# Running the unit 1 products of the first column groups at the start of each projection

## The diff under test

The units of the first `lead` column groups (9 for w12, qkv; 5 for w3, wo) with i = 1 are run first, back to back; their "a" weight blocks are loaded for that alone (as "e") and once more for unit 7. Their results go to DRAM through two buffers in turn and are read back into ZB1 before unit 6 of their group. In `build_x` the x blocks are taken in the order 0, 2, 3, 4; T1 = block 2 - block 0 and the weight sums of the first unit 5 come before blocks 3 and 4 are normalized (x blocks: 3 is the half of D, 4 that of C). The buffer for block B is now 2 instead of 1.

```diff
+LEAD = {"w12A": 9, "w3A": 5, "qkv": 9, "wo": 5, "w12C": 9, "w3C": 5}
+XBLOCK = ((0, (0, 0)), (2, (0, 1)), (3, (1, 1)), (4, (1, 0)))
...
+        for j in range(p.lead):
+            u = Unit()
+            u.i, u.j, u.g = 1, j, 0
+            p.units.append(u)
         for j in range(p.J):
-            if j == 0:
-                order = (1, 5, 7, 6, 4)
-            else:
-                order = (5, 1, 7, 6, 4)
-            for i in order:
+            for i in (5, 7, 6, 4) if j < p.lead else (5, 1, 7, 6, 4):
...
+        for j in range(p.lead):
+            p.loads.append(("e", j))
         for j in range(p.J):
-            for b in (("a", third, "d") if j == 0 else (third, "d", "a") if not p.again
-                      else (third, "a", "d")):
+            for b in (third, "d", "a") if not p.again else (third, "a", "d"):
                 p.loads.append((b, j))
...
-                        for k, (kh, T) in ((0, (0, 0)), (1, (0, 1)), (3, (1, 1)), (4, (1, 0))):
+                        for k, (kh, T) in XBLOCK:
+                            if k == 4:
+                                for _ in range(2 if q else 0):
+                                    raw_load(g, n)
+                                    n += 1
                             g.dma_start(out=block4(k), in_=src[kh, T]).then_inc(xg[k], 16)
...
                             sy.wait_ge(aev, v.ev1)
-                            sy.dma_start(out=p1d[p.name][v.j], in_=zb[ZB1][:, :]
-                                         ).then_inc(zst[ZB1], 16)
+                            sy.dma_start(out=p1d[p.name][v.j], in_=zb[v.zb][:, :]
+                                         ).then_inc(zst[v.zb], 16)
+                            if p.ln and v.g == 0 and v.j == p.lead - 5:
+                                sy.wait_ge(dX, p.dxD)
+                                sy.dma_start(out=xn[p.name][1, 1], in_=block4(3)
+                                             ).then_inc(xst[0], 16)
+                            if p.ln and v.g == 0 and v.j == p.lead - 3:
+                                sy.wait_ge(dX, p.dxC)
+                                sy.dma_start(out=xn[p.name][1, 0], in_=block4(4)
+                                             ).then_inc(xst[1], 16)
+                        if v is not None and v.i == 5 and v.j < p.lead:
+                            if v.j:
+                                sy.wait_ge(zst[ZB1], 16 * p.st4[v.j - 1])
...
+                            sy.dma_start(out=zb[ZB1][:, :], in_=p1d[p.name][v.j]
+                                         ).then_inc(zld[ZB1], 16)
...
+                if p.ln:
+                    norm(0, 0, p.dxA)
+                    norm(2, 1, p.dxB)
+                    v.wait_ge(dX, p.dxB)
                 else:
-                    v.wait_ge(xl[1], 16 * p.xl[1])
+                    v.wait_ge(xl[0], 16 * p.xl[0])
+                    v.wait_ge(xl[2], 16 * p.xl[2])
+                v.tensor_sub(block4(1), block4(2), block4(0)).then_inc(dX, 1)
+                sub_blocks(v, 1, p.dxT1r)
+                weights(v, p, p.at[(5, 0)])
+                if p.ln:
+                    norm(3, 1, p.dxD)
+                    v.wait_ge(dX, p.dxD)
+                else:
                     v.wait_ge(xl[3], 16 * p.xl[3])
-                    v.wait_ge(xl[0], 16 * p.xl[0])
-                    v.wait_ge(xl[4], 16 * p.xl[4])
-                v.tensor_sub(block4(2), block4(3), block4(1)).then_inc(dX, 1)
+                v.tensor_sub(block4(2), block4(3), block4(2)).then_inc(dX, 1)
+                if p.ln:
+                    norm(4, 0, p.dxC)
+                    v.wait_ge(xst[0], 16 * p.nxst)
                 v.wait_ge(dX, p.dxT3r)
-                v.tensor_sub(block4(1), block4(1), block4(0)).then_inc(dX, 1)
-                sub_blocks(v, 1, p.dxT1r)
-                if p.ln:
-                    v.wait_ge(xst[0], 16 * p.nxst)
-                    v.wait_ge(xst[1], 16 * p.nxst)
                 v.tensor_add(block4(3), block4(2), block4(0)).then_inc(dX, 1)
                 sub_blocks(v, 2, p.dxT2r)
...
-                    if q == 0:
-                        build_x(v, p, q)
-                        weights(v, p, p.at[(5, 0)])
-                    else:
-                        weights(v, p, p.at[(5, 0)])
-                        build_x(v, p, q)
+                    build_x(v, p, q)
...
-                        if s + 1 < nu and s > 0:
+                        if s + 1 < nu and s > p.lead - 1:
                             weights(v, p, p.units[s + 1])
```

More of the change, by code:

```diff
@@ L41, in slots @@
 def slots(projs):
-    last = {"c": 6, "d": 4, "a": 1, "s1": 6, "b": 2, "s": 3}
+    last = {"e": 1, "c": 6, "d": 4, "a": 1, "s1": 6, "b": 2, "s": 3}
     busy = [(-1, None, None)] * NRAW
@@ L52, in slots @@
             p.nth[(b, j)] = n
-            busy[k] = (10000 * q + p.at[(last[b], j)].s, p, (b, j))
+            i = 7 if b == "a" and j < p.lead else last[b]
+            busy[k] = (10000 * q + p.at[(i, j)].s, p, (b, j))
     return [(b[1].nth[b[2]]) for b in busy]
@@ L72, in plan @@
         p.units, p.blocks, p.loads = [], [], []
-        for j in range(p.J):
-            if j == 0:
-                order = (1, 5, 7, 6, 4)
-            else:
-                order = (5, 1, 7, 6, 4)
-            for i in order:
+        p.lead = LEAD[p.name]
+        for j in range(p.lead):
+            u = Unit()
+            u.i, u.j, u.g = 1, j, 0
+            p.units.append(u)
+        for j in range(p.J):
+            for i in (5, 7, 6, 4) if j < p.lead else (5, 1, 7, 6, 4):
                 u = Unit()
@@ L118, in plan @@
             if u.i == 1:
-                u.zb = ZB1
+                u.zb = (ZB1, ZB6)[u.j % 2] if u.g == 0 else ZB1
             elif u.i == 5:
@@ L148, in plan @@
                 p.U[q] = n["U"]
-        p.st1, p.st4 = {}, {}
-        for j in range(p.J):
-            zst[ZB1] += 1
-            p.st1[j] = zst[ZB1]
+        p.st1, p.st4, p.ld1 = {}, {}, {}
+        for j in range(p.lead):
+            zst[p.at[(1, j)].zb] += 1
+            p.st1[j] = zst[p.at[(1, j)].zb]
+        p.stlead = zst[ZB6]
+        for j in range(p.J):
+            if j < p.lead:
+                zld[ZB1] += 1
+                p.ld1[j] = zld[ZB1]
+            else:
+                zst[ZB1] += 1
+                p.st1[j] = zst[ZB1]
             zst[ZB1] += 1
@@ L201, in plan @@
                 else:
-                    zst[b.zb] += 1
+                    zst[b.zb] += 2
                     b.zst = zst[b.zb]
@@ L249, in build_program @@
     gatedst = {"w12A": xn["w3A"], "w12C": xn["w3C"]}
-    blkno = {"a": 0, "b": 1, "c": 2, "d": 3}
+    blkno = {"e": 0, "a": 0, "b": 1, "c": 2, "d": 3}
     st = ExitStack()
@@ L349, in build_program @@
                 ndx += 4
-                p.dxA, p.dxB, p.dxD, p.dxC = ndx + 4, ndx + 8, ndx + 12, ndx + 16
-                ndx += 16
+                p.dxA, p.dxB = ndx + 4, ndx + 8
+                p.dxT1r, p.dxT1 = ndx + 9, ndx + 13
+                p.dxD, p.dxT3r, p.dxC = ndx + 17, ndx + 18, ndx + 22
+                p.dxT2r, p.dxT3 = ndx + 23, ndx + 27
+                ndx += 27
                 nxst += 1
@@ L355, in build_program @@
                 nax += 6
-            p.dxT3r, p.dxT1r, p.dxT1 = ndx + 1, ndx + 2, ndx + 6
-            p.dxT2r, p.dxT3, p.dxT4, p.dxT2 = ndx + 7, ndx + 11, ndx + 12, ndx + 16
-            ndx += 16
+            else:
+                p.dxT1r, p.dxT1 = ndx + 1, ndx + 5
+                p.dxT3r, p.dxT2r, p.dxT3 = ndx + 6, ndx + 7, ndx + 11
+                ndx += 11
+            p.dxT4, p.dxT2 = ndx + 1, ndx + 5
+            ndx += 5
             p.dxC2, p.dxD2 = ndx + 4, ndx + 8
@@ L362, in build_program @@
             if not p.ln:
-                for k in (0, 1, 3, 4):
+                for k in (0, 2, 3, 4):
                     nx[k] += 1
@@ L395, in wsrc_of @@
                 return wsum
-            key = {1: ("a", j), 4: ("d", j), 6: ("s1" if p.again else "c", j), 2: ("b", j),
+            key = {1: ("a" if u.g else "e", j), 4: ("d", j), 6: ("s1" if p.again else "c", j), 2: ("b", j),
                    3: ("s", j)}[u.i]
@@ L611, in raw_load @@
                             g.wait_ge(dS, q.at[(6, i)].S)
+                    elif c == "e":
+                        g.wait_ge(mm, q.at[(1, i)].mm1)
                     elif c == "a":
@@ L649, in _ @@
                             g.wait_ge(pst, o.npst)
-                        for k, (kh, T) in ((0, (0, 0)), (1, (0, 1)), (3, (1, 1)), (4, (1, 0))):
+                        for k, (kh, T) in XBLOCK:
[3 more added lines that the diff above has]
+                                    n += 1
                             g.dma_start(out=block4(k), in_=src[kh, T]).then_inc(xg[k], 16)
-                    nend = n + len(p.loads) - (3 if p.ln and q else 0)
+                    nend = sum(len(o.loads) for o in projs[:q + 1])
                     if p.name == "wo":
@@ L669, in _ @@
                 for q, p in enumerate(projs):
-                    if p.ln:
```

(66 more changed lines are left out.)

## What the kernel has to compute

```python
x = x + 0.5 * ffn(layernorm(x), w12, b12, w3, b3)   # w12: 4096 -> 2*4096, w3: 4096 -> 4096
x = x + attn(layernorm(x), Wq, Wk, Wv, Wo)          # 32 heads, 8 kv heads, over the heads of one position
x = x + 0.5 * ffn(layernorm(x), w12, b12, w3, b3)

def ffn(x, w12, b12, w3, b3):
    x1, x2 = split(x @ w12.T + b12, 2)
    return (silu(x1) * x2) @ w3.T + b3
```

## The kernel as it stood

| what | before |
|---|---|
| time, median of 3 runs | 4070.88 us (4049.06 to 4072.97) |
| span of the profiled execution (slowest of 8 cores) | 4075.3 us (cores 4029.4 to 4075.3) |
| TensorE busy | 3269.5 us, 80% |
| VectorE busy | 2497.8 us, 61% |
| ScalarE busy | 1419.5 us, 35% |
| transfers | 717.76 MB, mean 176 GB/s |
| software-issued queue (weights, x) | 49.2% of the 16 DMA engines' span |
| one weight block, from issue to landing (median) | 10.7 us |
| one unit 1 at full clock (chain of waits) | 6.91 us |
| one group of five units in qkv, in w3A (chain of waits) | 32.15 us, 36.7 us |
| qkv: x read issued, first unit 7 starts | 1450.61 us, 1552.42 us |
| w3A: first unit 7 starts | 998.97 us |

### Profiler output for the unedited kernel

One profiled execution on the slowest core, in us unless ns is written; L12 is line 12 of the kernel. 1 busy time (PEld: TensorE's weight loads), 2 busy tenths in 40 slices (PEclk: granted clock), 3 DMA queues, 4 the chain that ended last, 5 costly groups with the idle time before them and its releaser, 6 DMA issues.

```text
span 4075.3 us, 70695 instructions; the slowest of 8 cores (4029.4 to 4075.3 us)
## 1 busy us (share of the span) xinstructions
PE 3269.5 (80%) x25184; PEld 2389.2 (59%) x25184; DVE 2497.8 (61%) x2981; ACT 1419.5 (35%) x3171; POOL 206.9 (5%) x424
## 2 busy tenths in 40 slices
PE   4499998893997728999765499782899999958987
PEld 1366666772665616676664266561666667845766
DVE  2765566775565666666555556566555557756667
ACT  3133333551433412333323133341333334522333
POOL 0000000000000000000001000000000000000000
PEclk8799999996999969999885699996999999979999
DMA  8377777894888995777995588898355558975798
GB/s 136 93 151 154 159 148 184 207 210 143 188 179 230 229 212 122 159 165 182 212 216 165 150 189 181 227 242 192 88 118 126 117 120 226 219 200 135 173 238 259
DMA packets 215573, 717.76 MB, mean 176 GB/s; under 512 B 18880, under 2 KB 76224, under 8 KB 160192
## 3 DMA queue, kind: packets, MB, share of 16 engines
q0 software_dynamic: 51264, 381.80, 49.2%
q1 hardware_dynamic: 163968, 331.45, 24.4%
HBM read 816.04 MB, written 182.45 MB: 245 GB/s over the span
## 4 chain that ended last, share of the span: by engine, by line
PE 59%; DMA 20%; DVE 9%; issue 5%; ACT 4%; SPq 1%; another core or an unknown queue 0%; DVEq 0%; ACTq 0%; POOL 0%; POOLq 0%
PE bk L806 37%; PE bk L901 21%; DMA x<-xs 3%; DMA xs<-x 2%; ACT fin L1084 1%; DMA xs<-qd 1%; DMA zb<-u_w3A 1%; DMA xs<-xn_w3C 1%; DMA xs<-xin 1%; DMA zb<-p_qkv 1%; ACT fin L1082 1%; DMA zb<-u_qkv 1%; DMA out<-xs 1%; DVE raw L1159 1%; DMA xs<-xn_wo 1%
## 5 line engine op out<-in xcount | busy, mean ns | idle before, releaser
L901 PE MATMUL bk<-xs,raw 128*128 128x512 f16 x4352 | 975.4, 383 | 142.9 <-DVE xs L1245 67.6
L901 PEld LDWEIGHTS bk<-xs,raw 128*128 128x128 f16 x4352 | 428.8, 99 | 640.3 <-issue 163.8
L806 PE MATMUL bk<-xs,raw 128*128 128x256 f16 x4896 | 627.3, 280 | 147.9 <-DVE wla L1114 74.2
L806 PE MATMUL bk<-xs,wlb 128*128 128x256 f16 x5440 | 662.2, 274 | 47.3 <-ACT e1b L1047 47.2
L806 PE MATMUL bk<-xs,wla 128*128 128x256 f16 x5440 | 659.9, 274 | 48.4 <-ACT e1a L1047 48.2
L806 PE MATMUL bk<-xs,wsum 128*128 128x256 f16 x3264 | 419.4, 280 | 295.7 <-DVE xs L1218 156.9
L806 PEld LDWEIGHTS bk<-xs,raw 128*128 128x128 f16 x4896 | 488.6, 100 | 222.7 <-issue 154.9
L806 PEld LDWEIGHTS bk<-xs,wlb 128*128 128x128 f16 x5440 | 532.0, 99 | 136.8 <-issue 65.1
L806 PEld LDWEIGHTS bk<-xs,wla 128*128 128x128 f16 x5440 | 529.8, 98 | 138.1 <-issue 68.0
L806 PEld LDWEIGHTS bk<-xs,wsum 128*128 128x128 f16 x3264 | 326.5, 100 | 372.5 <-issue 300.0
L1139 DVE TENSOR_TENSOR wsum<-raw 128x4096 f16<-128x4096 f16 x44 | 100.8, 2291 | 236.5 <-PE bk L806 236.5
(11 more groups left out here) (127 smaller groups left out, 3510.3 us busy)
## 6 DMA issues: line engine op xcount, KB each, us to landing
raw<-w POOLq DMA_DIRECT2D x168, 1024.0 KB, 10.7
raw<-s_w12A POOLq DMA_DIRECT2D x48, 1024.0 KB, 7.3
raw<-wqkv POOLq DMA_DIRECT2D x48, 1024.0 KB, 11.4
raw<-wo POOLq DMA_DIRECT2D x32, 1024.0 KB, 11.4
raw<-s_w3A POOLq DMA_DIRECT2D x24, 1024.0 KB, 9.3
s_w12A<-raw SPq DMA_DIRECT2D x16, 1024.0 KB, 8.3
x<-fin SPq DMA_DIRECT2D x32, 512.0 KB, 6.4
x<-xs SPq DMA_DIRECT2D x32, 512.0 KB, 8.0
```

The source lines that it names most:

```text
L806: r = t.matmul(ps, wt[:, woff + 128 * c:woff + 128 * c + 128], mv[:, c], start=(first and c == 0), stop=(c == 7), skip_group_check=not first)
L901: r = t.matmul(ps, W[:, o:o + 128], xb[:, kk, c], start=(kk == 0 and c == 0), stop=(kk == 1 and c == 7))
```

## Measured

New time over old: 1.0461, so slower.

| what | before | after |
|---|---|---|
| time, median | 4066.54 us (4 runs, 4049.06 to 4072.97) | 4248.69 us (4 runs, 4235.19 to 4269.3) |
| ratio after / before | | 1.0461, 95% interval 1.041 to 1.0513 |
| span of the profiled execution | 4075.3 us | 4257.5 us |
| TensorE busy | 3269.5 us | 3364.2 us |
| VectorE busy | 2497.8 us | 2496.4 us |

The kernel is 4.6% slower. (In some executions, of every kernel, the cores of one half of the chip run at a lower TensorE clock and take some per cent longer; the ratios leave these out, as do the times given for the last experiment, where three of five, 4447.69 to 4579.68 us, were such.) VectorE does the same work. TensorE runs the same 25184 matmuls and is busy 95 us longer with them: more of them ran at a lower clock.

A forecast was written before the change was run, and what follows sets the result against it. TensorE was taken to bound the steady groups and to idle behind VectorE at six product starts. Gains of 92 us there less 37 us given back made net 55 us: forecast 4016 us, range 3960 to 4085.

The forecast's parts named there:

- The waits at the six starts and what the leading products save there: At the six product starts TensorE waits behind VectorE; leading products of 6.91 us fill that time, gaining 92 us in sum.
- the reading that qkv gains next to nothing: At the qkv start unit 7 starts near 1605 us, against 1607 for the same work before: gain 0 to 5 us.
- four x blocks at 12.4 us and eight weight blocks at 6.4 us from 1451 us: At the qkv start, the blocks still to come were to end near 1557 us, before sums and activation work.
- 1 us a group over 42 groups: In the leading groups, transfers and reads of spilled products give back perhaps 1 us each, put at 37 us over 42.
- A leading group keeps its transfers but loses 6.9 us of TensorE: In leading groups transfers then nearly fill what TensorE time is left: 29.7 against 29.8 us in w3A, 24.4 against 25.2 in qkv.
- The way named for a slower end: Spilled-product reads hold VectorE 3 us in each of 42 groups: 126 us lost, 4105 us; slower by over 1%: chance 0.13.

The follow-up runs named there:

- the last experiment: The changed kernel with 20 matmuls nobody reads put ahead of unit 7 in 28 of 36 groups: 4223.26 and 4230.1 us, 1.028 of the kernel before.

## Review

### Why the prediction was wrong

The main cause: the change takes unit 1 out of the leading groups, and unit 1 was what TensorE did while VectorE made the weight sum of unit 7. Units 5 and 7 both take their weights from the one buffer `wsum`. Before, VectorE could write unit 7's sum during the 6.9 us of unit 1. Now the two units are neighbours, VectorE has to wait until unit 5 has been multiplied, and TensorE waits 5.34 us for the sum, in 36 of the 42 leading groups. The matmuls behind a gap run at a lower clock and take longer, by 2.7 us in w12A. The span splits up like this (the kernel after against the one before; a leading group is compared with a group of five units less the 6.91 us of unit 1; 8 or 4 such groups a product):

| product | gain at the start, forecast | measured | loss per leading group | groups |
|---|---|---|---|---|
| w12A | 27 us | 25.9 us | 8.05 us | 8 |
| w3A | 21 us | 18.2 us | 6.87 us | 4 |
| qkv | 0 to 5 us | -1.1 us | 7.63 us | 8 |
| wo | 21 us | 16.5 us | 6.78 us | 4 |
| w12C | 0 to 5 us | 6.1 us | 8.15 us | 8 |
| w3C | 21 us | 21.6 us | 7.55 us | 4 |
| sum | 92 us | 87.2 us | | 275.4 us |

275.4 - 87.2 - 3.7 us (the first unit 1 started earlier) = 184.5 us; the spans differ by 4257.5 - 4075.3 = 182.2 us.

- **The waits at the six starts and what the leading products save there: right**, 87 us where 92 were forecast. So was the reading that qkv gains next to nothing: the weight sums of the first unit 5 stand ahead of the norms of the last two x blocks in VectorE's order, and their block D is behind ten other weight blocks (nine for the leading products, then block C). VectorE stood still for 59.55 us there, and unit 7 started 132.5 us after the first unit 1, against 131.4 us for the same work before (76.2 us, and eight products fewer). Two of the forecast's figures do not come out as written: four x blocks at 12.4 us and eight weight blocks at 6.4 us from 1451 us end at 1552 and not at 1557, and 1 us a group over 42 groups is 42 us and not 37. Both are small against the miss.
- **"A leading group keeps its transfers but loses 6.9 us of TensorE", with 1 us a group given back: this step failed.** It took a leading group to need its TensorE time or its transfer time, whichever is longer. It did not ask what the taken unit had covered. A group of four units took 34.0 us in w12A where one of five had taken 32.9. The loss is 6.8 to 8.2 us a group, 275 us in 36 groups in place of 37 us over all 42; so a net gain of 55 us was forecast and a loss of 182 us came.
- **The way named for a slower end, reads of spilled results holding VectorE in each group, did not come.** In the leading groups the DMA share was 0.66 in w12A and 0.75 in qkv. With unit 7's sum written over a weight block that was no longer needed, and all of the change's transfers kept, the kernel came to 0.996 of the time before (0.991 to 1.001) instead of 1.046. The kernel before, changed only in the order of the units (5, 7, 1, 6, 4 in the same 36 groups) and with no transfer added, showed the same 5.34 us waits 36 times, and a group took 40.0 us instead of 32.9 on a core at full clock. It took 4433 us against 4086; 252 us of that are the 36 gaps by this figure, and the rest goes with a slower clock in parts of that run, whose cause is open.
- **The lower clock behind a gap was left out of the sum.** When the gaps were filled with 20 matmuls whose results nobody reads, in 28 groups, the granted clock of the leading groups of w12A was 1.00 instead of 0.90, a group took 31.3 us instead of 34.0, and the kernel came to 1.028 of the time before. About a third of the loss in such a group is thus clock, two thirds idle time.

The Trainium skill says in "TensorE: Matmul & The Clock Gate", in the part on the HAM clock gate, that the array runs at 1.2 GHz when it has been idle and at 2.4 GHz when busy, and that "the default state is throttled, and activity releases the throttle." The trace agrees: after 5.34 us of idle time 16 matmuls of 256 columns took 3.57 us, half the pace of the 1.91 us that they take otherwise, and filling the idle time with useless matmuls gave the full pace back.

### What to carry to other kernels

Before a piece of work is moved away from where it stands, look at what the other engines do while it runs. Here both neighbours of the moved unit used one buffer, and the 6.9 us of the unit were the time in which the buffer was refilled; the chain from the end of one user through VectorE to the start of the next, 5.34 us, could be read from the trace of the kernel before, at any place where the two users already are neighbours (its very first unit 7):

```profile
164.44 3.57 PE L806 MATMUL bk<-xs,wsum 128*128 128x256 f16 x16 [5.34 <-DVE wlb L1114]
```

Moving work to fill a hole of 40 to 60 us six times is no gain if it opens a hole of 5 us 36 times, each with a slow start behind it.

### What the runs showed of the hardware

- In w12A a gap of 5.34 us in TensorE's work costs 8.0 us: about 40 matmuls of 256 columns behind it take 7.1 us instead of 4.5.
- In the experiments there was a third pace of TensorE beside the full and the half one: 32 matmuls of 512 columns in 8.58 us, where they take 7.07 us at full clock. With the order alone changed, core 5 held it from 560 to 700 us at a granted clock of 0.81, with TensorE busy 139 of the 140 us, so no gap explains it. Cores 0, 1 and 4 had 0.81 there too, and cores 2, 3, 6 and 7 had 1.00.
- The Trainium skill, in "TensorE: Matmul & The Clock Gate", under "Seeing it yourself", tells of a peak-current limit that holds a whole die at 13/16 of the clock once three of its cores run dense matmuls. The 0.81 of these runs fits that figure. The rest does not: two cores of each die had it while the other two did not, and in the profile of the kernel before all eight cores had 1.00 from 1640 to 1900 us, with TensorE busy for all of these 260 us on each. Where the two differ, the measurement decides.
